# Row maxima of the attention scores on 64 of 128 array rows, two heads in turn, and an expert width of 192 split as 96 and 96

## The diff under test

The maxima use four of the six part products (64 rows). The even heads have them in rows 0 to 63 and the odd ones in rows 64 to 127, and their `max` matmuls alternate; the mask is added by two matmuls of 64 rows on the same half. The transposed scores still use all six products; for odd heads they span 128 rows, with zeros between. In a step the order becomes some maxima, the four `st`, the other maxima, `pv`. The loads of q and k for a group go in 20 transfers in place of 9. In the experts the 192 hidden values are transposed and multiplied as 96 and 96, and one ScalarE copy takes both transposes in place of two.

```diff
+LOADS = [(z, 64 * odd + row, odd, k, n) for odd in (0, 1)
+         for z, row, k, n in ((0, 0, 0, 2), (0, 32, 0, 2), (1, 0, 0, 1), (1, 16, 0, 1), (1, 32, 1, 1), (1, 48, 1, 1))]
+LOADS += [(z, 64 - 64 * odd + row, odd, k, 1) for odd in (0, 1) for z, row, k in ((0, 0, 2), (0, 16, 0), (1, 0, 0), (1, 16, 2))]
+NL = len(LOADS)
...
-    for j in range(4):
+    for j in (0, 2):
         for t in range(16):
             for kc in range(t // 4 + 1):
                 yield ("max", g, j, t, kc)
-        yield ("neg", g, j)
-        yield ("nturn", g, j)
+                yield ("max", g, j + 1, t, kc)
+        for k in (j, j + 1):
+            yield ("neg", g, k)
+            yield ("nturn", g, k)
...
-            def one():
+            def maxima(upto):
                 nonlocal done
-                if done < want:
+                while done < upto:
                     unit(*mu[done])
                     done += 1
 
-            o("st", g, i, 0)
-            one()
-            o("st", g, i, 1)
-            o("exp", g, i, 0)
-            one()
+            maxima((done + want) // 4 * 2)
+            for j in range(4):
+                o("st", g, i, j)
+                if j % 2:
+                    o("exp", g, i, j // 2)
+            maxima(want)
...
-            o("st", g, i, 2)
-            one()
-            o("st", g, i, 3)
-            o("exp", g, i, 1)
-            while done < want:
-                one()
...
+        pick = A("pick", [128, 2, 128], BF16)
+        tri = A("tri", [128, 2, 128], BF16)
...
-                    dst, z, row, k, n = ((QO, 0, 0, 0, 3), (QO, 0, 48, 0, 2), (QO, 0, 80, 0, 1), (KO, 1, 0, 0, 1), (KO, 1, 16, 0, 1),
-                                         (KO, 1, 32, 0, 1), (KO, 1, 48, 1, 1), (KO, 1, 64, 1, 1), (KO, 1, 80, 2, 1))[part]
-                    sync.dma_start(dst[row:row + 16 * n, k3],
-                                   parts_d[b, h0:h0 + 4, z, k:k + n].rearrange("h k d t -> (k d) h t")).then_inc(s[f"l_g{k3}"], 16)
+                    z, row, odd, k, n = LOADS[part]
+                    sync.dma_start((QO, KO)[z][row:row + 16 * n, k3, odd:4:2, :],
+                                   parts_d[b, h0 + odd:h0 + 4:2, z, k:k + n].rearrange("h k d t -> (k d) h t")
+                                   ).then_inc(s[f"l_g{k3}"], 16)
...
                     for k in (0, 1):
-                        sync.dma_start(KO[96:98, k, :, :], KO[96:98, 2, :, :]).then_inc(s["l_ones"], 16)
+                        sync.dma_start(KO[96:98, k, 0:4:2, :], KO[96:98, 2, 0:4:2, :]).then_inc(s["l_ones"], 16)
+                        sync.dma_start(KO[32:64, k, 1:4:2, :], KO[32:64, 2, 1:4:2, :]).then_inc(s["l_ones"], 16)
+                        sync.dma_start(QO[34:64, k, 1:4:2, :], QO[34:64, 2, 1:4:2, :]).then_inc(s["l_ones"], 16)
...
-                    mm = pe.matmul(PB[:, bank, 0:n], QO[0:96, k3, j, 128 * t:128 * t + 128], KO[0:96, k3, j, 512 * kc:512 * kc + n],
+                    half = slice(64 * (j % 2), 64 * (j % 2) + 64)
+                    mm = pe.matmul(PB[:, bank, 0:n], QO[half, k3, j, 128 * t:128 * t + 128], KO[half, k3, j, 512 * kc:512 * kc + n],
                                    start=True, stop=True)
                     if kc == t // 4:
-                        mm = pe.matmul(PB[:, bank, n - 128:n], identb[:, :], m1[:, :], start=False, stop=True, skip_group_check=True)
+                        pe.matmul(PB[:, bank, n - 128:n], pick[half, 0, :], tri[half, 0, :], start=False, stop=True, skip_group_check=True)
+                        mm = pe.matmul(PB[:, bank, n - 64:n], pick[half, 1, :], tri[half, 1, 64:128], start=False, stop=True,
+                                       skip_group_check=True)
                     mm.then_inc(s["max"], 1)
...
-                    mm = pe.matmul(PB[:, j, 0:n], KO[0:98, k3, j, 128 * kt:128 * kt + 128], QO[0:98, k3, j, q0:q0 + n],
+                    rows = slice(0, 128 if j % 2 else 98)
+                    mm = pe.matmul(PB[:, j, 0:n], KO[rows, k3, j, 128 * kt:128 * kt + 128], QO[rows, k3, j, q0:q0 + n],
...
-                    pe.transpose(PB[:, 4 + k, 0:128], ha[:, k, 0:128], ident[:, :])
-                    pe.transpose(PB[0:64, 4 + k, 128:256], ha[:, k, 128:192], ident[:, :]).then_inc(s["ht"], 1)
+                    for f in (0, 1):
+                        mm = pe.transpose(PB[0:IH, 4 + k, 128 * f:128 * f + 128], ha[:, k, IH * f:IH * f + IH], ident[:, :])
+                    mm.then_inc(s["ht"], 1)
...
-                    pe.matmul(PB[:, bank, 0:256], haT[:, k, 0, :], W2[0][:, expert(n), :], start=True, stop=False)
-                    pe.matmul(PB[:, bank, 0:256], haT[0:64, k, 1, :], W2[1][0:64, expert(n), :], start=False, stop=True).then_inc(s["dn"], 1)
+                    for f in (0, 1):
+                        mm = pe.matmul(PB[:, bank, 0:256], haT[:, k, f, :], W2[f][:, expert(n), :], start=f == 0, stop=f == 1)
+                    mm.then_inc(s["dn"], 1)
...
+            for lo, v, cols in ((0, 0, 0), (0, 1, 64), (64, 0, 0), (64, 1, 64)):
+                half = slice(lo, lo + 64)
+                dve.tensor_copy(pick[half, v, cols:cols + 64], cons[half, 0, lo:lo + 64]).then_inc(s["c_k"], 1)
+                dve.tensor_copy(tri[half, v, cols:cols + 64], cons[half, 1, lo:lo + 64]).then_inc(s["c_k"], 1)
+            dve.tensor_copy(tri[0:64, 0, 64:128], cons[0:64, 1, 64:128]).then_inc(s["c_k"], 1)
...
-                        for half, rows in ((0, 128), (1, 64)):
-                            act.dma_start(W2[half][0:rows, lo:hi], w2[128 * half:128 * half + rows, lo:hi]).then_inc(s["l_ew2"], 16)
+                        for f in (0, 1):
+                            act.dma_start(W2[f][:, lo:hi], w2[IH * f:IH * f + IH, lo:hi]).then_inc(s["l_ew2"], 16)
...
-                    act.activation(haT[:, k, 0, :], PB[:, 4 + k, 0:128], ACT.Copy)
-                    act.activation(haT[0:64, k, 1, :], PB[0:64, 4 + k, 128:256], ACT.Copy).then_inc(s["haT"], 1)
+                    act.activation(haT[:, k], PB[0:IH, 4 + k, 0:256].rearrange("p (f q) -> p f q", f=2), ACT.Copy).then_inc(s["haT"], 1)
```

More of the change, by code:

```diff
@@ L19 @@
 E, I, G = 16, 192, 4
+IH = I // 2
 NE = E + 1
@@ L181, in plan @@
         if c == 5:
-            for part in range(9):
+            for part in range(NL):
                 o("loadg", 0, part)
@@ L308, in plan @@
             part = (i - 12 if g == 0 else i - 4)
-            if g < 14 and 0 <= part < 27 and part % 3 == 0:
-                o("loadg", g + 2, part // 3)
+            if g < 14 and 0 <= part < NL:
+                o("loadg", g + 2, part)
             if i == 8 and g < 15:
@@ L398, in program @@
         ident = A("ident", [128, 128], F32)
-        identb = A("identb", [128, 128], BF16)
-        m1 = A("m1", [128, 128], BF16)
+        pick = A("pick", [128, 2, 128], BF16)
+        tri = A("tri", [128, 2, 128], BF16)
         mhalf = A("mhalf", [128, 4], F32)
@@ L411, in program @@
         wts = A("wts", [128, NT, 4], F32)
-        tile_e = [A(f"tile_e{p}", [1, NI[p] + 1], I32) for p in range(PARTS)]
+        tile_es = A("tile_es", [33, NI[0] + 1], I32)
+        tile_e = [tile_es[32 * p:32 * p + 1, :] for p in range(PARTS)]
         gw_s = A("gw_s", [128, 2, 16], F32)
@@ L441, in program @@
         qo_at = A.at
-        QO = A("QO", [98, 3, 4, T], BF16)
+        QO = A("QO", [128, 3, 4, T], BF16)
         ko_at = A.at
-        KO = A("KO", [98, 3, 4, T], BF16)
+        KO = A("KO", [128, 3, 4, T], BF16)
         v_at = A.at
@@ L495, in program @@
         A.at = qo_at + w_end
-        W2 = [A("W20", [128, NE, 256], F32)]
+        W2 = [A("W20", [IH, NE, 256], F32)]
         GB = A("GB", [128, 4, 256], F32)
@@ L499, in program @@
         A.at = ko_at + w_end + 5 * 256 * 4
-        W2.append(A("W21", [128, NE, 256], F32))
+        W2.append(A("W21", [IH, NE, 256], F32))
         assert A.at <= v_at
@@ L504, in program @@
         ha = A("ha", [128, 2, I], F32)
-        haT = A("haT", [128, 2, 2, 128], F32)
+        haT = A("haT", [IH, 2, 2, 128], F32)
         yo = A("yo", [128, 2, 256], F32)
@@ L856, in expert @@
                     half = i // RB % 2 * RB
-                    pe.load(pe_regs[half:half + k], tile_e[p][0:1, i:i + k])
+                    pe.load(pe_regs[half:half + k], tile_e[p][:, i:i + k])
                     for j in range(k):
@@ L925, in _ @@
                     bank = u.bank[item]
-                    q.wait_ge(s[f"l_g{k3}"], 144 * (g // 3 + 1))
+                    q.wait_ge(s[f"l_g{k3}"], 16 * NL * (g // 3 + 1))
                     if item in freed:
                         q.wait_ge(*freed[item])
-                    mm = pe.matmul(PB[:, bank, 0:n], QO[0:96, k3, j, 128 * t:128 * t + 128], KO[0:96, k3, j, 512 * kc:512 * kc + n],
+                    half = slice(64 * (j % 2), 64 * (j % 2) + 64)
+                    mm = pe.matmul(PB[:, bank, 0:n], QO[half, k3, j, 128 * t:128 * t + 128], KO[half, k3, j, 512 * kc:512 * kc + n],
                                    start=True, stop=True)
```

(38 more changed lines are left out.)

## What the kernel has to compute

```python
h = layernorm(x) * (1 + ca) + sa                  # modulation by a gated projection of c
q, k, v = heads(h @ qkv_w + qkv_b)                # 16 heads of width 16
q, k = rotary(q), rotary(k)
scores = where(causal, q @ k.T * 16 ** -0.5, -inf)
x = x + ga * (softmax(scores) @ v @ out_w + out_b)
h = layernorm(x) * (1 + cb) + sb                  # 8192 rows of 256
tidx, tw = route(h)                               # 4 of 16 experts for each row
y = sum(tw * (silu(h @ w1[e].T) * (h @ w3[e].T)) @ w2[e].T for e in tidx)   # inner width 192
x = x + gb * (y + shared_expert(h))
```

## Where the time went without the edit

| | |
|---|---|
| time, median of 3 | 3594.65 us |
| profiled execution | 3586.43 us, span 3584.7 us |
| TensorE (PE) busy | 3228.1 us, 90% |
| VectorE (DVE) busy | 2286.8 us, 64% |
| ScalarE (ACT) busy | 1625.2 us, 45% |
| GpSimd (POOL) busy | 1316.0 us, 37% |
| PE and DVE busy in 700 to 1200 us (attention) | 483.75 and 406.21 of 500 us, granted clock 0.99 |
| PE and DVE busy in 2800 to 3200 us (experts) | 368.01 and 127.07 of 400 us, granted clock 0.94 |

### Profiler output for the unedited kernel

How to read it: one execution, slowest core, us unless ns; L and a number is a source line. 1 busy time by engine, 2 the same in 40 slices (tenths; PEclk the granted TensorE clock), 3 DMA queues, 4 the chain that set the end, 5 groups by cost and what they waited for, 6 DMA issues and landing times.

```text
span 3584.7 us, 50655 instructions
## 1 busy us (share of the span) xinstructions
PE 3228.1 (90%) x17108; PEld 1464.4 (41%) x17108; DVE 2286.8 (64%) x4981; ACT 1625.2 (45%) x2943; POOL 1316.0 (37%) x1684
## 2 busy tenths in 40 slices
PE   7776799999999999999999889989977789999888
PEld 4433233344333343233343222355544445555444
DVE  8886588887788877999877766125521123333466
ACT  3323466655566554556545556623322223333222
POOL 6765112135221343221275653430035633331453
PEclk9998899999999999999999999999987889999999
DMA  5733422233122222222342521432344534443564
GB/s 172 190 107 108 77 49 43 40 73 80 34 46 55 63 62 59 47 40 34 92 110 76 128 89 41 152 111 80 89 140 150 164 116 135 129 136 106 152 182 149
DMA packets 280105, 350.23 MB, mean 98 GB/s; under 512 B 58968, under 2 KB 236776, under 8 KB 279592
## 3 DMA queue, kind: packets, MB, share of 16 engines
q1 hardware_dynamic: 248972, 271.79, 29.2%
q0 software_dynamic: 30208, 71.87, 6.7%
q10 hardware_dynamic: 672, 3.34, 0.3%
HBM read 206.51 MB, written 139.21 MB: 96 GB/s over the span
## 4 chain that ended last, share of the span: by engine, by line
PE 69%; DVE 16%; issue 5%; another core or an unknown queue 3%; POOL 2%; DMA 2%; ACT 2%; SPq 1%; ACTq 0%; DVEq 0%; POOLq 0%
PE PB L1032 12%; PE PB L929 12%; PE PB L970 12%; DVE mx L1331 10%; PE PB L951 9%; PE PB L1058 6%; PE PB L1057 4%; PE PB L982 3%; PE PB L1044 2%; PE PB L1021 2%; PE PB L900 1%; PE PB L932 1%; DMA KO<-qk_parts 1%; PE PB L1045 1%
## 5 line engine op out<-in xcount | busy, mean ns | idle before, releaser
L1331 DVE TENSOR_REDUCE mx<-PB 128x1 f32<-128x512 f32 (+3 forms) x2560 | 1407.8, 602 | 285.7 <-PE PB L932 150.1
L1499 ACT ACTIVATE P<-PB 128x1024 f32<-128x1024 f32 (+3 forms) x1280 | 1102.0, 895 | 808.3 <-PE PB L951 758.9
L929 PE MATMUL PB<-KO,QO 96*128 96x512 bf16 (+3 forms) x2560 | 899.5, 357 | 105.4 <-DVE mx L1331 65.0
L951 PE MATMUL PB<-QO,KO 98*128 98x512 bf16 (+3 forms) x2560 | 823.3, 353 | 15.7 <-DVE PB L1356 11.6
L970 PE MATMUL PB<-P,V 128*17 128x512 f32 (+3 forms) x5120 | 604.8, 545 | 17.8 <-POOL P L1617 17.5
L1032 PE MATMUL PB<-W,xT 128*128 (+1 forms) x1400 | 549.3, 517 | 25.8 <-issue 18.4
L929 PEld LDWEIGHTS PB<-KO,QO 96*128 96x128 bf16 x2560 | 250.6, 98 | 785.4 <-DVE mx L1331 508.4
L1423 DVE TENSOR_TENSOR ha<-sl,PB 128x192 f32<-128x192 f32 x350 | 124.0, 354 | 575.6 <-ACT sl L1544 418.2
L1617 POOL TENSOR_SCALAR_AFFINE_SELECT P<-P 128x256 f32<-128x256 f32 x512 | 208.1, 416 | 583.1 <-ACT P L1499 577.9
L1680 POOL DMA_INDIRECT yg<-y_slots,sidu x256 | 244.6, 956 | 428.8 <-DVE acc L1415 226.6
L951 PEld LDWEIGHTS PB<-QO,KO 98*128 98x128 bf16 x2560 | 243.5, 100 | 248.3 <-ACT P L1499 93.2
(11 more groups left out here) (163 smaller groups left out, 3244.7 us busy)
## 6 DMA issues: line engine op xcount, KB each, us to landing
xq<-x_slots SPq DMA_DIRECT2D x286, 128.0 KB
y_slots<-yo SPq DMA_DIRECT2D x286, 128.0 KB
qk_parts<-pt SPq DMA_DIRECT2D x192, 128.0 KB, 2.4
KO<-qk_parts SPq DMA_DIRECT2D x96, 256.0 KB
rden<-rden_rows SPq DMA_DIRECT2D x256, 64.0 KB
QO<-qk_parts SPq DMA_DIRECT2D x16, 768.0 KB
v_rows<-vst SPq DMA_DIRECT2D x16, 544.0 KB, 3.4
V<-v_rows SPq DMA_DIRECT2D x16, 544.0 KB, 6.0
```

The lines of the kernel that those rows point to most:

```text
L929: mm = pe.matmul(PB[:, bank, 0:n], QO[0:96, k3, j, 128 * t:128 * t + 128], KO[0:96, k3, j, 512 * kc:512 * kc + n], start=True, stop=True)
L951: mm = pe.matmul(PB[:, j, 0:n], KO[0:98, k3, j, 128 * kt:128 * kt + 128], QO[0:98, k3, j, q0:q0 + n], start=True, stop=True)
L1331: dve.tensor_reduce(mx[:, j, t, kc:kc + 1], PB[:, u.bank[item], 0:n], AX.X, ALU.max).then_inc(s["mx"], 1)
L1499: act.activation(P[:, pbuf(g, i, p), :, 0:n], PB[:, 2 * p:2 * p + 2, 0:n], ACT.Exp, scale=0.25).then_inc(s["exp"], 1)
```

## Forecast, written ahead of the run

TensorE was taken to bound both stages. Halves (218 us) and masks (14), less shape changes (120) and partial overlap (40), gave attention about 70 us; the experts gave 65. Predicted 3460 us, between 3370 and 3560.

## Timing with the edit

New time over old: 1.0561, so slower.

The changed kernel takes 3795.16 us (median of 9 runs, 3784.72 to 3805.57) against 3594.15 us for the kernel before beside it (10 runs). The ratio is 1.0561, with a 95% interval of 1.0541 to 1.0580: slower by some 202 us. The profiled execution took 3787.92 us, with a span of 3786.2 us.

What follows compares the result with a forecast made beforehand.

Steps and rivals of the forecast that it cites:

- its first: Attention and experts: TensorE bounds both stages, busy 97% of the time in attention and 92% in the experts.
- the reason that the prediction named for a slower kernel: Halves don't overlap, extra shape changes and masks cost 150 us, kernel takes about 3680 us; chance of slower 0.09.
- 218 us for this term: Attention's products for the maxima: run side by side on two halves, they hold TensorE half as long, saving about 218 us.
- 40 us for pairs that overlap only in part: Attention's maxima: pairs overlapping only in part cost some 40 us, set against the gain from the halves.
- the price: Attention: each change of the array's shape costs TensorE about 0.1 us.
- the sum in attention: Attention: a step gets four shape changes instead of two; 600 steps times 0.2 us cost 120 us.
- bursts for three banks: Attention: products for VectorE's maxima come in bursts for three banks; VectorE's 1407.8 us set a floor; no price for bursts.
- 65 were forecast: Experts: equal halves avoid about 0.27 us of shape changing for each of 350 tiles, at most 95 us, counted as 65.

## Review

### Why the prediction was wrong

The forecast was 3460 us, between 3370 and 3560; the kernel took 3795.16 us against 3594.15, a ratio of 1.0561 (1.0541 to 1.0580).

**The main cause is the place of the product with v in the step.** The change puts the four transposed scores in a row and the product with v of two steps before at the end. That product gives back the probability buffer that the step's second exponential needs (five buffers, two a step), so the exponential waits for it, and the next step's third score waits for the exponential. In the changed kernel ScalarE waited 846 us for that product, in 625 places, and the transposed scores 159 us for ScalarE, against 3 us before. With only the product issued one step sooner the kernel took 3663.45 us, a ratio of 1.0150, ScalarE no longer waited for the product and the scores waited 4.8 us for ScalarE: 148 us. With maxima on the whole array in the same order, the late product cost 177 us (ratios 1.0456 and 0.9964). The granted clock has no part in it: in four groups of heads at a clock of 1.00 in both, a group took 125.0 us or more in the changed kernel and 110.9 us with the product a step sooner.

The step of the prediction that failed is its first: that TensorE bounds attention, so that the sum of its holds gives the time. It left out what TensorE itself waits for: its idle time in attention rose from 139 to 323 us. The kernel before had a product with v between the second and the third score; the forecast looked at the moved maxima and not at the moved product, and priced neither its buffers nor ScalarE.

**The halves do run side by side**, so the reason that the prediction named for a slower kernel, that they might not, was wrong. With the product with v a step sooner, a run in which neighbouring maxima lie on the same half took 3780.13 us against 3663.45 with pairs side by side: 134 us. Part of that goes with the granted clock, 0.92 against 0.96 in attention; in four groups of heads that both kernels went through at a clock of 1.00 (2.4 GHz), a group took 118.0 against 110.9 us, which makes 107 us for the 15 groups with maxima in attention. The forecast had 218 us for this term, less 40 us for pairs that overlap only in part. The order splits pairs (of 2400 maxima in attention, 526 are left over in rows of odd length, by the order list), which alone would leave some 170 of the 218 us, an estimate from that count. That TensorE's saving partly goes into waits for VectorE is likely, but was not shown apart.

**Yet the halves cost more than they bring.** The same step order on the whole array has the ratio 0.9964, with halves 1.0150: 67 us slower. By the order list the halves bring 1145 more changes of shape in attention and 184 in the stage before it; at the 0.10 us that the timeline shows for each (a 512-column product on a half holds TensorE 0.32 us before the whole array may start, where 0.22 are its own) that is 133 us. The forecast had the price right and, with 120 us, the sum in attention, and left out the first stage, which went from 344 to 366 us. In the groups at a clock of 1.00 changes and overlap about cancel: 110.5 us on the whole array, 110.9 with halves; 72 more changes in such a group come to 7.2 us, against the 7.1 us of overlap. So the 67 us lie elsewhere. In the two profiles the first stage is 19 us longer with halves, the first group 12 us, and the ninth to the fifteenth group, whose steps also carry the routing, 39 us together; in most of these groups the granted clock is lower with halves (0.83 against 0.89 in the first, 0.85 against 0.90 in the fourteenth). Whether the masks, the bursts or the clock cause it there was not told apart.

The Trainium skill ("TensorEngine Tiling (Array Packing)", Key Properties) says that a change of the tiling mode drains TensorE, while tiles of one mode work independently; the traces agree in so far as a change costs 0.10 us and three products on two halves are recorded in 0.60 us, against 0.82 us for three on one half.

**The changed order cost what the prediction only mentioned.** It said that the maxima now come in bursts for three banks, and gave that no price. The changed order alone, on the whole array and with the product with v a step sooner, cost 54 us (ratios 0.9815 to 0.9964), and TensorE's wait for the maxima rose from 67 to 115 us. With maxima over half of the columns, so that VectorE empties a bank sooner, the kernel with halves and the product a step sooner gained 138 us. But the kernel with the experts' part alone, with one maximum after each score, gained 123 us by the same step: VectorE's pace holds both, and the 15 us between them lie within the noise, so these runs do not show what the bursts add. Longer rows of maxima, with the product with v ahead of the scores, took 3967.76 us, and TensorE waited 301 us for VectorE's maxima. The same page of the Trainium skill ("TensorEngine Tiling (Array Packing)", PSUM Bottleneck) says that tiling speeds up TensorE but not the emptying of its banks; these runs agree, with the 138 us that faster emptying gave.

**The experts went as forecast.** Equal halves of 96 alone took 3535.08 us, a ratio of 0.9815: 66 us, where 65 were forecast. The second product holds TensorE 0.86 us, against 1.15. What part of the gain the single ScalarE copy has was not tried apart.

Put together from the ratios: experts -66, order of the step +54, halves in that order +67, late product with v +148, in all +203 us. These are differences along one chain of kernels, so they add up by construction; in another order a part can have another price, as the late product had 177 us without halves.

### What to carry to other kernels

When a change reorders the items of a shared list, follow every item that moved, not only the one the change is about: ask which buffer it gives back, who asks for that buffer next, and whether that one now stands ahead of it. Before counting the columns that packed products save, count the changes of shape and the leftovers of odd rows: here the changes, at 0.10 us each, about ate the overlap. An engine that shares a few banks with TensorE can hold it without a long idle row, as VectorE did here by some 120 us, so spread its work evenly. And compare what a change gives TensorE in stretches with the same granted clock before believing the difference of the whole times.

### What was not expected of the hardware

The kernel with the experts' part alone became 123 us faster by the ratios when VectorE's maxima took half of the columns (3535 to 3416 us), though TensorE's recorded idle time for those maxima was 67 us in all and only fell to 39 us; its wait for the negated maxima fell from 47 to 17 us. The rest does not stand in those rows. TensorE's recorded busy time fell too, from 3115 to 3063 us, with the same instructions. Idle time in the records starts at a matmul's modelled end, some 0.16 us after the next one could have started (0.38 us recorded, 0.22 from start to start), so a short wait can hide in what counts as busy.

The granted clock stayed low with TensorE busy: in the run with neighbouring maxima on one half it fell from 1.00 to 0.50 (1.2 GHz) at 999.7 us, during a wait of 1.15 us, and stayed there for 51.2 us, though TensorE was recorded as busy for 50.70 of the 51 us from 1000 on.
